# A selective-scan block on eight cores: half of the output weights kept on chip, projection weights as bf16 copies, carries by a maximum, four state buffers

**Trace summary.** One profiled execution on the slowest core, in us unless ns is written; L12 is line 12 of the kernel. 1 busy time (PEld: TensorE's weight loads), 2 busy tenths in 40 slices (PEclk: granted clock), 3 DMA queues, 4 the chain that ended last, 5 costly groups with the idle time before them and its releaser, 6 DMA issues.

```text
span 3552.8 us, 63572 instructions; the slowest of 8 cores (3494.4 to 3552.8 us)
## 1 busy us (share of the span) xinstructions
PE 2392.4 (67%) x21376; PEld 1638.1 (46%) x21376; DVE 2626.0 (74%) x1337; ACT 2079.8 (59%) x2410; POOL 1438.5 (40%) x1328
## 2 busy tenths in 40 slices
PE   2656767765677776675568777676657767677759
PEld 1444545554444454443345445454444444445434
DVE  3867888888777776775977778677687776677746
ACT  4556776664565665664456656665545556566632
POOL 2523222227334334343844444343483434334333
PEclk9777887887888888887788888888878878888879
DMA  5589888886899999899689999999969988999893
GB/s 113 93 151 145 152 152 140 132 146 107 152 199 203 168 195 196 182 187 204 115 167 201 207 199 179 185 207 181 186 117 198 184 184 166 185 188 179 185 237 119
DMA packets 1308652, 602.79 MB, mean 170 GB/s; under 512 B 1227248, under 2 KB 1227504, under 8 KB 1308144
## 3 DMA queue, kind: packets, MB, share of 16 engines
q1 hardware_dynamic: 1265488, 474.38, 70.0%
q0 software_dynamic: 42848, 124.34, 16.5%
HBM read 303.42 MB, written 48.23 MB: 99 GB/s over the span
## 4 chain that ended last, share of the span: by engine, by line
DMA 24%; PE 23%; issue 15%; DVE 14%; ACT 10%; SPq 10%; POOL 3%; DVEq 0%; ACTq 0%; POOLq 0%
DMA wo_c<-h_WoU 8%; SPq L263 7%; DVE hb_a L728 7%; DVE hb_b L728 6%; PE pM_t L386 5%; PE pY_t L379 5%; DMA hT_a<-hb_b 3%; PE pX_b L360 3%; PE pM_t L489 3%; PE pM_t L444 2%; DMA hT_c<-hb_a 2%; DMA hT_b<-hb_b 2%; ACT dA_c L613 2%; ACT dA_b L613 2%; DMA hT_c<-hb_b 2%
## 5 line engine op out<-in xcount | busy, mean ns | idle before, releaser
L624 ACT ACTIVATE ff<-pM_t,st 128x512 f32<-128x512 f32 x48 | 37.3, 777 | 549.0 <-PE pM_t L489 549.0
L379 PE MATMUL pY_t<-CD,hT_a 128*128 128x128 bf16 x2736 | 243.1, 240 | 155.5 <-DMA hT_a<-hb_b 88.0
L379 PE MATMUL pY_t<-CD,hT_c 128*128 128x128 bf16 x2728 | 244.9, 242 | 126.8 <-DMA hT_c<-hb_a 71.8
L379 PE MATMUL pY_t<-CD,hT_b 128*128 128x128 bf16 x2728 | 241.9, 240 | 123.8 <-DMA hT_b<-hb_a 79.0
L386 PE MATMUL pM_t<-xnT,wx 128*128 128x512 bf16 x1024 | 311.0, 447 | 17.6 <-DMA wx<-Wx 10.1
L871 POOL TENSOR_TENSOR rr<-xres,ff 128x512 f32<-128x512 f32 x48 | 61.0, 1271 | 646.4 <-ACT ff L624 637.3
L379 PEld LDWEIGHTS pY_t<-CD,hT_a 128*128 128x128 bf16 x2736 | 202.0, 109 | 243.9 <-issue 210.1
L379 PEld LDWEIGHTS pY_t<-CD,hT_c 128*128 128x128 bf16 x2728 | 203.2, 110 | 217.7 <-issue 185.5
L379 PEld LDWEIGHTS pY_t<-CD,hT_b 128*128 128x128 bf16 x2728 | 200.2, 109 | 213.4 <-issue 180.6
L386 PE MATMUL pM_t<-xnT,wz 128*128 128x512 bf16 x1024 | 264.4, 393 | 0.0
L360 PE MATMUL pX_b<-BD,dtuT_a 128*128 128x128 bf16 x2048 | 181.2, 240 | 89.6 <-DVE hb_b L728 56.5
(11 more groups left out here) (189 smaller groups left out, 6700.0 us busy)
## 6 DMA issues: line engine op xcount, KB each, us to landing
wo_a<-h_WoU SPq DMA_DIRECT2D x96, 512.0 KB, 5.7
wo_b<-h_WoU SPq DMA_DIRECT2D x96, 512.0 KB, 5.0
wo_c<-h_WoU SPq DMA_DIRECT2D x96, 512.0 KB, 5.5
wx<-Wx POOLq DMA_DIRECT2D x64, 256.0 KB, 7.3
wz<-Wz POOLq DMA_DIRECT2D x64, 256.0 KB, 5.3
xin<-x POOLq DMA_DIRECT2D x28, 512.0 KB, 8.2
ygt<-h_yg POOLq DMA_DIRECT2D x28, 512.0 KB, 7.4
xres<-x POOLq DMA_DIRECT2D x28, 512.0 KB, 9.2
```

What stands on the lines that cost most here:

```text
L379: ins = tensor.matmul(pYt[:, tok(tb)], hT[g % NH][:, tb, :], CD[:, n, tb, :], start=False, stop=(n == NS - 1 and tb % 4 == 3))
L624: scalar.activation(out=ff[:, 0:512], in_=M0, func=AF.Identity, scale=st1[:, qp // 2, 2:3], bias=st1[:, qp // 2, 1:2]).then_inc(aOY, 1)
```

**Starting point.**

| | us |
|---|---|
| time, median of 3 (lowest to highest) | 3574.6 (3572.97 to 3587.22) |
| profiled execution, its own time | 3554.36 |
| its span on the slowest core, core 4 (all cores 3494.4 to 3552.8) | 3552.8 |
| busy: TensorE (PE) / VectorE (DVE) / ScalarE (ACT) / GpSimd (POOL) | 2392.4 / 2626.0 / 2079.8 / 1438.5 |
| 16 DMA engines: share of the hardware queue / software queue | 70.0% / 16.5% |
| mean granted clock of TensorE, slowest core | 0.827 |
| TensorE waiting for a transposed state `hT`, 130 to 990 us | 167.2 |

**Task.**

```python
xn = layernorm(x)                                   # no gain, no bias
# attention part: a selective scan (Mamba block) on xn, D_INNER = 2048, D_STATE = 16
x_s, z, B_s, C_s, dt = split(xn @ W_in.T)           # 2048, 2048, 16, 16, 64
x_s = silu(causal_conv4(x_s) + conv_b)
dt  = softplus(dt @ W_dt.T + b_dt)
h_t = exp(dt_t * A) * h_(t-1) + dt_t * B_t * u_t    # one state for each (channel, n)
y_t = sum over n of h_t * C_t,  + u_t * D
y   = y * silu(z)
attn = layernorm(xn + y @ W_out.T) * ln_g + ln_b
# feed-forward part: one dequantised product
ffn = (xn @ CB.T) * (SCB / 127) + bias
out = x + attn + ffn
```

**Change tried.**

- Output weights: six buffers instead of three. The two steps of a 128-token tile take the two halves in an order that alternates from tile to tile, so the half that ends one tile begins the next, and each unit is used in two steps running; six loads for two steps instead of twelve. In every second tile the units of a half come in reverse, and the two accumulators change places.
- Projection weights: read as f32 by the software queue in the first window alone; the sync queue stores a bf16 copy in DRAM, and loads that in the later windows.
- Carries: `tensor_reduce` with `max` over one element instead of `tensor_copy`, right behind the fourth scan instead of one scan later; none in the last window.
- States: one ring of four buffers instead of two times four, freed when the transpose has landed; four `hT` instead of three; `do_y` runs three scans behind instead of two.
- The sync queue also issues the token loads (`ygt`, `xnt`), and `dtp` goes through DRAM; `xin` is dropped, and `ff` takes its place.
- Projections of a step's first phase begin one scan earlier, and wait for, and are taken by, halves of `pM`.
- In the tail, six units stay in their buffers and six are loaded into `BD`.

```diff
-NH = 3
+NH = 4
+LAG = 3
...
+        def wo_units(q):
+            e = q % 2
+            return [6 * e + r for r in range(6)] if q // 2 % 2 == 0 else [11 - 6 * e - r for r in range(6)]
...
+        wo_slot = {k: k for k in range(6)}
+        wo_loads = [(k, k, None) for k in range(6)]
+        for q_ in range(NOQ):
+            for r_, unit_ in enumerate(wo_units(q_)):
+                wo_use.append((wo_slot[unit_], wo_count[wo_slot[unit_]]))
+                if q_ % 2 == 0:
+                    slot_ = wo_slot.pop(unit_)
+                    nxt_ = wo_units(q_ + 1)[r_]
+                    wo_slot[nxt_] = slot_
+                    wo_loads.append((nxt_, slot_, 6 * q_ + r_))
+                    wo_count[slot_] += 1
...
             def turn_h(g):
                 sync.wait_ge(vS, g + 1)
                 if g >= NH:
                     sync.wait_ge(pY, g - NH + 1)
-                b, n = divmod(g, 4)
-                sync.dma_start_transpose(out=hT[g % NH][:], in_=hb[b % 2][:, n, :]).then_inc(qH[g % NH], 16)
+                sync.dma_start_transpose(out=hT[g % NH][:], in_=hb[:, g % NH, :]).then_inc(qH[g % NH], 16)
+            def wx_keep(p):
+                if p < NJ:
+                    sync.wait_ge(qWx, 16 * (p + 1))
+                    sync.dma_start(out=h_Wx[p].rearrange("p (k c) -> p k c", c=128), in_=wx[:]).then_inc(qWxs, 16)
...
+            def wx_load(p):
+                if NJ <= p < NSTEP:
+                    sync.wait_ge(qWxs, 16 * NJ)
+                    sync.wait_ge(pXS, 2 * p)
+                    sync.dma_start(out=wx[:], in_=h_Wx[p % NJ].rearrange("p (k c) -> p k c", c=128)).then_inc(qWxl, 16)
...
                 for n in range(NS):
                     if s >= 0:
                         turn_h(16 * s + n)
-                    if n == 0 and q is not None and q >= 1:
-                        wo_load(6 * q + 1)
-                        wo_load(6 * q + 2)
+                    if q is not None and q % 2 == 0 and n in (13, 15):
+                        wo_load(6 + 3 * q + (n - 13) // 2)
+                    if q is not None and q % 2 == 1 and n in (1, 4, 6, 8):
+                        wo_load(6 + 3 * (q - 1) + {1: 2, 4: 3, 6: 4, 8: 5}[n])
+                    if s == NJ - 1 and n in (5, 7, 9, 11, 13, 15):
+                        wo_load((n - 5) // 2)
...
+                    if n == 3:
+                        wx_keep(s + 2)
+                    if n == 4 and kind1 == "x":
+                        wx_load(s + 2)
+                    if n == 4 and kind1 == "z":
+                        wz_load(s + 1)
+                    if n == 9:
+                        wz_keep(s + 1)
...
-                    if n == 12 and q is not None:
-                        wo_load(6 * q + 3)
-                    if n == 13 and q is not None:
-                        wo_load(6 * q + 4)
-                    if n == 14 and q is not None:
-                        wo_load(6 * q + 5)
-                        wo_load(6 * q + 6)
...
-                    if 0 <= 16 * s + n - 2:
-                        do_y(16 * s + n - 2)
+                    if q is not None and n in (11, 12, 13, 14):
+                        m0, m1 = {11: (0, 4), 12: (4, 10), 13: (10, 17), 14: (17, 24)}[n] if i is not None else {
+                            11: (0, 6), 12: (6, 12), 13: (12, 18), 14: (18, 24)}[n]
+                        half_tile(q, m0, m1)
+                    if 0 <= 16 * s + n - LAG:
+                        do_y(16 * s + n - LAG)
...
             def scan(g):
-                if g >= 8:
-                    vector.wait_ge(pY, g - 7)
-                if n % 4 == 0 and b >= 2:
-                    vector.wait_ge(vK, tiny + min(b - 1, NB - 4 * NJ))
+                if g >= NH:
+                    vector.wait_ge(qH[g % NH], 16 * (g // NH))
+                if n % 4 == 0 and g >= 4:
+                    vector.wait_ge(vK, tiny + min(g // 4, NB - 4 * NJ))
...
             def end_batch(b):
-                    c0 = j * NS + 4 * q
-                    vector.tensor_copy(out=carry[:, c0:c0 + 4], in_=hb[b % 2][:, :, T - 1]).then_inc(vK, 1)
+                vector.wait_ge(vS, 4 * b + 4)
+                vector.tensor_reduce(out=carry[:, 4 * b % (NJ * NS):4 * b % (NJ * NS) + 4], in_=hb[:, :, T - 1:T],
+                                     axis=mybir.AxisListType.X, op=ALU.max).then_inc(vK, 1)
             for g in range(NG):
                 scan(g)
-                if g % 4 == 0 and g >= 4:
-                    end_batch(g // 4 - 1)
-            end_batch(NB - 1)
+                if g % 4 == 3 and g < NG - NJ * NS:
+                    end_batch(g // 4)
```

More of the change, by code:

```diff
@@ L74, in build_nc @@
             "qC", "qCW", "qWS", "qXW", "qXL", "qLN", "qWx", "qWz")]
+        qWxs, qWzs, qWxl, qWzl, qDS, qDL = [sem(n) for n in ("qWxs", "qWzs", "qWxl", "qWzl", "qDS", "qDL")]
         qX1 = [sem("qX1a"), sem("qX1b"), sem("qX1c")]
@@ L279, in _ @@
                         turn_h(16 * s + n)
-                    if n == 0 and q is not None and q >= 1:
-                        wo_load(6 * q + 1)
-                        wo_load(6 * q + 2)
+                    if q is not None and q % 2 == 0 and n in (13, 15):
[4 more added lines that the diff above has]
+                        wo_load((n - 5) // 2)
+                    if q is not None and q % 2 == 0 and n == (7 if j == 0 else 1):
+                        t = q // 2
+                        if t >= 1:
+                            sync.wait_ge(pOU, 6 * q)
+                        if t % NTB == 0:
+                            for k in range(2):
+                                sync.wait_ge(qYS[k], 16 * (NJ // 2) * (t // NTB + 1))
+                        sync.dma_start(out=ygt[:], in_=h_yg[:, :, tok(t)]).then_inc(qYT[0], 16)
+                    if q is not None and q % 2 == 0 and n == 3:
+                        t = q // 2
+                        if t >= 1:
+                            sync.wait_ge(pOU, 6 * q)
+                        if t == 0:
+                            sync.wait_ge(qXS[0], 16 * NTB)
+                        sync.dma_start(out=xnt[:], in_=h_xnT[:, :, tok(t)]).then_inc(qXL, 16)
+                    if n == 1 and j == NJ - 1 and s >= 0 and w + 1 < NW:
+                        sync.wait_ge(qDS, 16 * NTB * (w + 1))
+                        sync.wait_ge(pDT, s + 1)
+                        sync.dma_start(out=dtp[:], in_=h_dt[w + 1]).then_inc(qDL, 16)
                     if n == 2 and i is not None:
@@ L388, in project, with evacuated, half_tile @@
                     ins.then_inc(pZ, 1)
-                if ks[-1] == NK - 1 and kind == "x" and h == 1:
+                if ks[-1] == NK - 1 and kind == "x":
                     ins.then_inc(pXS, 1)
             def weights_wait(kind, p):
-                if kind == "x":
[L394 to L403, removed]
-                elif kind == "z":
-                    tensor.wait_ge(aZ, 2 * p + 2)
+                first, later = (qWx, qWxl) if kind == "x" else (qWz, qWzl)
+                if p < NJ:
+                    tensor.wait_ge(first, 16 * (p + 1))
+                else:
+                    tensor.wait_ge(later, 16 * (p - NJ + 1))
+                if kind == "x" and p >= 1 and p % NJ == 0:
+                    tensor.wait_ge(qXW, 16 * (p // NJ))
+            def evacuated(kind, p, h):
+                if kind == "x":
+                    tensor.wait_ge(aXS, 2 * p + h + 1)
+                elif kind == "z":
+                    tensor.wait_ge(aZ, 2 * p + h + 1)
+            def half_tile(q, m0, m1):
+                units = wo_units(q)
+                for m in range(m0, m1):
+                    r, k = divmod(m, 4)
+                    unit = units[r]
+                    slot, count = wo_use[6 * q + r]
+                    split = 8 if ff_first(q) else 16
+                    if k == 0:
+                        tensor.wait_ge(qWO[slot], 16 * count)
+                    c = unit % 6
+                    lhs = xnt[:, 4 * c + k, :] if c < 2 else ygt[:, 4 * (c - 2) + k, :]
+                    ins = tensor.matmul(M0 if m < split else M1, lhs, wo[slot][:, k, :], start=(m in (0, split)), stop=(m in (split - 1, 23)))
+                    if k == 3:
+                        ins.then_inc(pOU, 1)
             for s in range(-1, NSTEP):
@@ L466, in _ @@
                         if kind2 is not None:
-                            evacuated(kind2, p2)
+                            evacuated(kind2, p2, 0)
                         elif qp is not None:
-                            tensor.wait_ge(aOY, qp + 1)
-                            tensor.wait_ge(aOF, qp + 1)
+                            tensor.wait_ge(aOA, qp + 1)
                         if i is not None:
+                            evacuated(kind2, p2, 1)
                             ln_small(i)
[L474 to L478, removed]
-                            tensor.wait_ge(aSM, i + 1)
[L480 to L490, removed]
@@ L491, in _ @@
-                    if 0 <= 16 * s + n - 2:
```

(76 more changed lines are left out.)

195 lines of the change are left out of this document (103 added, 92 removed).

**Estimate beforehand.** The 1024 scans set the floor, 2390 us of a 3553 us span, much of the rest being VectorE waiting, mostly for TensorE's products. Sum: 3575 - 200 - 100 - 50 + 50 = 3275 us, range 3090 to 3480 us.

**Outcome.** New time over old: 0.891, so faster.

| | before | after |
|---|---|---|
| time, median (lowest to highest), us | 3573.8 (3556.1 to 3587.2) | 3184.6 (3177.1 to 3188.0) |
| ratio, 95% interval | | 0.891 (0.886 to 0.897) |
| profiled execution, span of its slowest core, us | 3554.4, 3552.8 | 3187.0, 3185.4 |
| busy, us: PE / DVE / ACT | 2392.4 / 2626.0 / 2079.8 | 2287.1 / 2452.0 / 2244.6 |
| windows one to four, us | 758, 878, 871, 824 | 752, 747, 749, 727 |

The kernel became 10.9% faster. The windows are counted from the first scan of each to the first of the next, the fourth to the end of its last scan. Some executions of most kernels here, with a lower granted clock on the cores of one die or both, take longer; the experiments' medians and ratios leave them out. The first window, which has no output product, gains 6 us; the other three gain 350 us of the 389.

The account below looks back on a forecast made before the run.

Parts of the forecast that it names:

- Output weights, 200 us of the sum: TensorE's output product: six unit loads per two steps instead of twelve halve the waits' cause and free DMA engines; some 200 us gained.
- two thirds of the 324 us: Share of TensorE's waits for output weight units, 1000 to 3400 us, counted as gained: some 200 us.
- The carries, 100 us of the sum: VectorE's carry copies, 240 us, become one-element maxima of 0.15 us each; about 100 us gained in the end.
- about half of the 210 us saved to reach the end: VectorE's carries: only about 100 us counts, since scans after a late copy often wait for TensorE anyway.
- Reading the states three groups behind, 50 us, from the first window: TensorE's 167 us of waits for transposed states in the first window are partly hidden by later reading: about 50 us gained.
- New waits, 50 us against: Four state buffers freed by the transpose's landing, and a sync queue issuing more loads and copies in order: about 50 us lost.

**Why the prediction was right, and where its steps were not.**

The forecast was 3275 us, 3090 to 3480, and faster; the time was 3184.6 us. Direction and range held; the gain was 389 us where 300 had been forecast. The largest term was right in size. That the sum came out as near as it did is in part luck: two terms were too high, and some 140 us came from changes that the sum did not hold.

The main cause: TensorE no longer stops at the end of a step for output weight units that are still on their way. In the changed kernel none of its waits is for a unit any more, where it had waited 324 us, and in windows two to four VectorE's scans wait 75 us for TensorE's products, where they had waited 511 us. With the three late unit loads of each step left out of the old kernel, and nothing else changed, the time fell from 3570.1 to 3355.4 us, 215 us of the 389.

- **Output weights, 200 us of the sum.** The size was right, one of the two reasons was not. I had counted the halved traffic as part of the gain, because the DMA engines read 84 to 92% busy. Putting the 138 loads back into the changed kernel gave 3177.6 us, no more than without them. Leaving out about as many bytes of the units that were never late gave the old kernel some 60 us (0.4 to 2.8% of its time) where the late ones gave 215. What counted was when a unit is asked for: into three buffers the second half of a step's units could be loaded only once the first half had been used, in the middle of the product; with six buffers the loads are spread over the two steps, and each can start while other units are being used.
- **A wait removed is not all gained.** The forecast took two thirds of the 324 us as gained and let the rest of the waits for units stay. In the old kernel without its late loads the waits went altogether, 333 us between 850 and 3400 us, but TensorE's waits for transposed states there rose from 246 to 457 us, and 215 us were gained. That this is two thirds again is luck.
- **The carries, 100 us of the sum.** The step that failed was "about half of the 210 us saved to reach the end". The maximum does take 159 ns and saves 210 us of VectorE time in all; but putting the copy back into the changed kernel cost 15 us (25 by the ratios), and putting the maximum into an old kernel relieved of late units and of a GpSimd burst gave 31 us, neither clear of the uncertainty. The scans after a late copy mostly had to wait for TensorE or ScalarE in any case: with the copy back, VectorE spent 111 us more on the carries and its scans waited 116 us less.
- **Reading the states three groups behind, 50 us, from the first window.** Undone in the changed kernel it costs 20 us (27 by the ratios), within the uncertainty; added alone to an old kernel without late units it gave 22 us. The place was wrong: the first window went from 758 to 752 us. The forecast had taken two stretches of its rows, 860 and 770 us long, for the first and the fourth window, and so the first for a slow one; counted from scan to scan the first took 758 us and the fourth 824. There TensorE's waits for states fell by 190 us, and the scans waited for ScalarE's decays instead (305 us, 105 without the distance). ScalarE's copy of the result, which the change moves along, stands in the way there; whether moving it avoids this was not shown.
- **New waits, 50 us against.** Scans do wait for the transposes that free their buffers, 81 us in the first window and 123 us in the other three. With the states read two groups behind these waits are gone and the time is no shorter, so their sum is not their price. No run took the four-buffer ring back by itself, and that price is not known.
- **What the sum had not.** GpSimd's loads of input rows and projection weights, which used to start right behind the store of an output tile and the load of its residual, were worth 59 to 75 us when they were moved in an old kernel without late units. The change moves the row load, and for three of four windows the weight loads go to the sync queue as bf16. Why the move helps was not shown: the waits for transposed states, which I had blamed, fell by 15 us only.

In ratios the steps from the old kernel are 5.8% for the late units, 1.8% for the two GpSimd loads, 0.8% for the maximum, and 2.5%, 80 to 90 us, that no run isolates. That remainder holds the earlier projections, the new order on ScalarE together with the distance, and the token loads on the sync queue; which of them it is stays open.

**What to carry to other kernels.**

Ask of each load not how many bytes it moves but when its buffer comes free, and how long before its use it can be issued: twice the buffers with the same traffic took away a stall that half the traffic with the same buffers kept, where the loads left out were those that had come in time. Look for the stalls by position in the step (the time from one main instruction to the next, by its number) rather than by totals, and expect that a wait taken away hands part of itself to the next one in the same in-order engine. Before you call DMA engines full, add traffic.

**What the runs showed of the hardware.**

**A four-column copy that takes 18 us.** In the kernel before, the carry copies took between 0.14 and 20.2 us on the slowest core. The timeline at the turn of a window shows one of them beside GpSimd's row of instructions:

```profile
2604.11 1.93 POOL L811 TENSOR_TENSOR BD<-identb,CB_b 128x1024 bf16<-128x1024 bf16 x1
2605.97 17.94 DVE L738 CAST carry<-hb_b 128x4 f32<-128x4 bf16 x1
2605.99 1.91 POOL L819 TENSOR_TENSOR CD<-identb,CB_b 128x1024 bf16<-128x1024 bf16 x1
...
2621.41 1.25 POOL L873 TENSOR_TENSOR ff<-ff,scb 128x512 f32<-128x512 f32 x1
2622.63 1.25 POOL L875 TENSOR_TENSOR xres<-xres,lnb 128x512 f32<-128x512 f32 x1
2623.83 2.33 DVE L728 TENSOR_TENSOR_SCAN hb_a<-dA_b,carry,pX_b 128x1024 bf16<-128x1024 f32 x1
2624.03 1.26 POOL L878 TENSOR_TENSOR xres<-xres,ff 128x512 f32<-128x512 f32 x1
```

The copy is over at 2623.91 us, 0.03 us after a GpSimd instruction ends (2623.88), and 0.12 us before the next one starts; until then they had run without a gap. It waited out not one instruction but a dozen that stood back to back. In the same place of the changed kernel GpSimd runs the same builds, and the maximum takes 0.16 us while one of them is running; with the plain copy put back there, it took 11.21 us:

```profile
2342.48 1.92 POOL L937 TENSOR_TENSOR CD<-identb,CB_b 128x1024 bf16<-128x1024 bf16 x1
...
2344.16 0.16 DVE L854 TENSOR_REDUCE carry<-hb 128x4 f32<-128x4 bf16 x1
...
2344.35 1.92 POOL L929 TENSOR_TENSOR BD<-identb,CB_b 128x1024 bf16<-128x1024 bf16 x1
2344.47 2.35 DVE L848 TENSOR_TENSOR_SCAN hb<-dA_a,carry,pX_a 128x1024 bf16<-128x1024 f32 x1 [0.15 <-DVE carry L854]
```

The Trainium skill, "SBUF — State Buffer", section "Who interferes with whom", says that a copy on VectorE can take the port pair that it shares with GpSimd, so that one of the two stands for the whole of the other's instruction, and that `tensor_reduce` on trn2 never does. The trace agrees in that all 192 maxima took 157 to 163 ns each; the copy's 17.94 us go beyond what it says, for they are those of a whole row of instructions.

**TensorE's clock.** Windows two to four hold the same work, and TensorE's busy time in them fell from 1773.87 to 1670.05 us (15859 and 15854 matmul records) as the granted clock rose from 0.83 to 0.89. In the kernel before, a stall cost beyond its own length. In one turn of a step the granted clock was 1.00 (2.4 GHz) from 2010 to 2013 us, where four products of 128x512 took 1.02 us. Then TensorE stood idle for 6 us waiting for a unit. From 2019.1 to 2021.6 us the clock was 0.50 (1.2 GHz), and four such products took 1.87 us at it; from 2023.09 to 2023.9 us it was 1.00 again. Eight products of `do_X` took 1.06 us at 2021.69 us and 0.61 us at 2023.09 us.

The higher clock by itself is a small part of the gain. The changed kernel with 138 loads put back took 3177.6 us at a mean granted clock of 0.88 and 3234.0 us at 0.78; the old kernel without late units, with GpSimd's loads moved and the maximum, took 3264.1 us at 0.86 and 3281.7 us at 0.78. By these, an estimate, the rise from 0.83 to 0.88 is worth 10 to 30 us of the 389.
